# RWKV time mixing: products on VectorE instead of GpSimd, differences clipped by ReLU on ScalarE

### What is the reference?

```python
w = -jnp.exp(time_decay)
u = time_first

def step(carry, kv):
    aa, bb, pp = carry
    kt, vt = kv
    ww = u + kt
    p = jnp.maximum(pp, ww)
    e1 = jnp.exp(pp - p)
    e2 = jnp.exp(ww - p)
    out = (e1 * aa + e2 * vt) / (e1 * bb + e2)
    ww2 = pp + w
    p2 = jnp.maximum(ww2, kt)
    e1b = jnp.exp(ww2 - p2)
    e2b = jnp.exp(kt - p2)
    return ((e1b * aa + e2b * vt, e1b * bb + e2b, p2), out)
...
x = x + jnp.einsum('btd,de->bte', r * wkv, wo)
```

### What was edited?

The four differences, the three products with v or `num` and the last product leave GpSimd, which has no block in this phase any more. VectorE now makes two differences with a scalar (`lead` and `lead_now`) instead of `top`, and the four products. ScalarE makes the arguments of the exponentials from the two differences by four ReLUs into single tiles, and takes the exponentials with a scale of -1 and without the biases. The order of VectorE's sums is new.

```diff
--- before.py
+++ after.py
@@ -1822,17 +1822,18 @@
...
-        a_keep, a_new, p_keep, p_new, top = (pair(n) for n in ("a_keep", "a_new", "p_keep", "p_new", "top"))
+        lead, lead_now = pair("lead"), pair("lead_now")
+        a_keep, a_new, p_keep, p_new = (s.sb(n, [P, S]) for n in ("a_keep", "a_new", "p_keep", "p_new"))
...
@@ -1915,8 +1916,7 @@
             def take_k(b):
                 act.wait_ge(kvr_ready, 3 * b + 1)
                 if b >= 2:
-                    act.wait_ge(a_ready, b - 1)
-                    act.wait_ge(p_ready, b - 1)
+                    act.wait_ge(lead_ready, b - 1)
                 nc.scalar.activation(ks[b % 2][:, :], kvr[0][:, :], ACT.Copy).then_inc(k_ready, 1)
 
             def take_v(b):
@@ -1931,22 +1931,31 @@
                     act.wait_ge(fb_ready, b - 2)
                 nc.scalar.activation(rs[b % 3][:, :], kvr[2][:, :], ACT.Exp, scale=-1.0).then_inc(r_ready, 1)
 
+            def clip(b):
+                act.wait_ge(lead_ready, b + 1)
+                if b:
+                    act.wait_ge(f_ready, b)
+                x, now = lead[b % 2][:, :], lead_now[b % 2][:, :]
+                nc.scalar.activation(a_keep[:, :], x, ACT.Relu, scale=-1.0)
+                nc.scalar.activation(a_new[:, :], x, ACT.Relu)
+                nc.scalar.activation(p_keep[:, :], now, ACT.Relu)
+                nc.scalar.activation(p_new[:, :], now, ACT.Relu, scale=-1.0).then_inc(clipped, 1)
+
             def first_exps(b):
                 p = b % 2
-                act.wait_ge(a_ready, b + 1)
+                act.wait_ge(clipped, b + 1)
                 if b >= 2:
                     act.wait_ge(num_ready, b - 1)
-                nc.scalar.activation(e_keep[p][:, :], a_keep[p][:, :], ACT.Exp, bias=V("w"))
-                nc.scalar.activation(e_new[p][:, :], a_new[p][:, :], ACT.Exp).then_inc(e_ready, 1)
+                nc.scalar.activation(e_keep[p][:, :], a_keep[:, :], ACT.Exp, scale=-1.0)
+                nc.scalar.activation(e_new[p][:, :], a_new[:, :], ACT.Exp, scale=-1.0).then_inc(e_ready, 1)
 
             def second_exps(b):
                 p = b % 2
-                act.wait_ge(p_ready, b + 1)
                 if b >= 2:
                     act.wait_ge(fa_part, b - 1)
                     act.wait_ge(fb_ready, b - 1)
-                nc.scalar.activation(f_keep[p][:, :], p_keep[p][:, :], ACT.Exp)
-                nc.scalar.activation(f_new[p][:, :], p_new[p][:, :], ACT.Exp, bias=V("time_first")).then_inc(f_ready, 1)
+                nc.scalar.activation(f_keep[p][:, :], p_keep[:, :], ACT.Exp, scale=-1.0)
+                nc.scalar.activation(f_new[p][:, :], p_new[:, :], ACT.Exp, scale=-1.0).then_inc(f_ready, 1)
 
             nc.scalar.activation(decay[:, :], V("time_decay"), ACT.Exp).then_inc(decay_exp, 1)
             act.wait_ge(set_up, 3)
@@ -1955,53 +1964,7 @@
                 nc.scalar.activation(root[:, :], tmp[:, :], ACT.Sqrt, bias=eps[:, :]).then_inc(root_ready, 1)
             act.wait_ge(scaled, 1)
             for n in STEPS:
-                run(n, (scale, 4), (take_k, 2), (keep, 3), (first_exps, 1), (take_v, 2), (take_h, 3), (second_exps, 1), (take_r, 2))
-
-        @block.gpsimd
-        def _(pool):
-            tt = nc.gpsimd.tensor_tensor
-
-            def output(b):
-                pool.wait_ge(fa_ready, b + 1)
-                if b >= 2:
-                    pool.wait_ge(att_ready, b - 1)
-                tt(y[b % 2][:, :], fa[b % 2][:, :], inverse[b % 2][:, :], ALU.mult).then_inc(y_ready, 1)
-
-            def with_v(b):
-                p = b % 2
-                pool.wait_ge(e_ready, b + 1)
-                pool.wait_ge(v_ready, b + 1)
-                if b >= 2:
-                    pool.wait_ge(num_ready, b - 1)
-                tt(ev[p][:, :], e_new[p][:, :], vs[p][:, :], ALU.mult).then_inc(ev_ready, 1)
-                pool.wait_ge(f_ready, b + 1)
-                if b >= 2:
-                    pool.wait_ge(fa_ready, b - 1)
-                tt(fv[p][:, :], f_new[p][:, :], vs[p][:, :], ALU.mult).then_inc(fv_ready, 1)
-
-            def arguments(b):
-                p = b % 2
-                pool.wait_ge(peaked, b + 1)
-                if b >= 2:
-                    pool.wait_ge(e_ready, b - 1)
-                tt(a_keep[p][:, :], peak[p][:, 0:S], peak[p][:, 1:], ALU.subtract)
-                tt(a_new[p][:, :], ks[p][:, :], peak[p][:, 1:], ALU.subtract).then_inc(a_ready, 1)
-                pool.wait_ge(top_ready, b + 1)
-                if b >= 2:
-                    pool.wait_ge(f_ready, b - 1)
-                tt(p_keep[p][:, :], peak[p][:, 0:S], top[p][:, :], ALU.subtract)
-                tt(p_new[p][:, :], ks[p][:, :], top[p][:, :], ALU.subtract).then_inc(p_ready, 1)
-
-            def part_of_fa(b):
-                p = b % 2
-                pool.wait_ge(num_ready, b + 1)
-                pool.wait_ge(f_ready, b + 1)
-                if b >= 2:
-                    pool.wait_ge(y_ready, b - 1)
-                tt(fa[p][:, :], f_keep[p][:, :], num[:, 0:S], ALU.mult).then_inc(fa_part, 1)
-
-            for n in STEPS:
-                run(n, (output, -1), (with_v, 0), (arguments, 1), (part_of_fa, 0))
+                run(n, (scale, 4), (take_k, 2), (keep, 3), (clip, 1), (first_exps, 1), (take_v, 2), (take_h, 3), (second_exps, 1), (take_r, 2))
 
         @block.vector
         def _(dve):
@@ -2017,33 +1980,39 @@
                 p = b % 2
                 dve.wait_ge(k_ready, b + 1)
                 if b >= 2:
-                    dve.wait_ge(a_ready, b - 1)
-                    dve.wait_ge(p_ready, b - 1)
+                    dve.wait_ge(lead_ready, b - 1)
+                    dve.wait_ge(clipped, b - 1)
                 nc.vector.tensor_tensor_scan(peak[p][:, 1:], decay_row[:, :], ks[p][:, :], -1e38, ALU.add, ALU.max).then_inc(peaked, 1)
                 dve.wait_ge(peaked, b + 1)
-                stt(top[p][:, :], ks[p][:, :], V("time_first"), peak[p][:, 0:S], ALU.add, ALU.max).then_inc(top_ready, 1)
+                stt(lead_now[p][:, :], ks[p][:, :], V("time_first"), peak[p][:, 0:S], ALU.add, ALU.subtract)
+                stt(lead[p][:, :], peak[p][:, 0:S], V("w"), ks[p][:, :], ALU.add, ALU.subtract).then_inc(lead_ready, 1)
 
             def sums(b):
                 p = b % 2
                 dve.wait_ge(e_ready, b + 1)
                 nc.vector.tensor_tensor_scan(den[:, 1:], e_keep[p][:, :], e_new[p][:, :], 0.0, ALU.mult, ALU.add).then_inc(den_ready, 1)
+                dve.wait_ge(v_ready, b + 1)
+                tt(ev[p][:, :], e_new[p][:, :], vs[p][:, :], ALU.mult).then_inc(ev_ready, 1)
+                dve.wait_ge(f_ready, b + 1)
+                tt(fv[p][:, :], f_new[p][:, :], vs[p][:, :], ALU.mult).then_inc(fv_ready, 1)
+                dve.wait_ge(den_ready, b + 1)
+                link(tt(fb[p][:, :], f_keep[p][:, :], den[:, 0:S], ALU.mult))
                 dve.wait_ge(ev_ready, b + 1)
-                if b:
-                    dve.wait_ge(fa_part, b)
                 nc.vector.tensor_tensor_scan(num[:, 1:], e_keep[p][:, :], ev[p][:, :], 0.0, ALU.mult, ALU.add).then_inc(num_ready, 1)
-                dve.wait_ge(f_ready, b + 1)
-                dve.wait_ge(den_ready, b + 1)
-                if b >= 2:
-                    dve.wait_ge(y_ready, b - 1)
-                link(tt(fb[p][:, :], f_keep[p][:, :], den[:, 0:S], ALU.mult))
                 link(tt(fb[p][:, :], fb[p][:, :], f_new[p][:, :], ALU.add))
+                dve.wait_ge(num_ready, b + 1)
+                tt(fa[p][:, :], f_keep[p][:, :], num[:, 0:S], ALU.mult).then_inc(fa_part, 1)
                 dve.wait_ge(r_ready, b + 1)
                 stt(fb[p][:, :], rs[b % 3][:, :], 1.0, fb[p][:, :], ALU.add, ALU.mult).then_inc(fb_ready, 1)
-                dve.wait_ge(fb_ready, b + 1)
-                nc.vector.reciprocal(inverse[p][:, :], fb[p][:, :])
                 dve.wait_ge(fa_part, b + 1)
                 dve.wait_ge(fv_ready, b + 1)
                 tt(fa[p][:, :], fa[p][:, :], fv[p][:, :], ALU.add).then_inc(fa_ready, 1)
+                dve.wait_ge(fb_ready, b + 1)
+                link(nc.vector.reciprocal(inverse[p][:, :], fb[p][:, :]))
+                dve.wait_ge(fa_ready, b + 1)
+                if b >= 2:
+                    dve.wait_ge(att_ready, b - 1)
+                tt(y[p][:, :], fa[p][:, :], inverse[p][:, :], ALU.mult).then_inc(y_ready, 1)
 
             def add(b):
                 dve.wait_ge(att_ready, b + 1)
```

More of the change, by code:

```diff
@@ L1831, in rwkv_mix_phase @@
         (loaded, chain, w_ready, decay_exp, set_up, var_ready, root_ready, scaled, staged, kept, turned, h_ready, kvr_ready, k_ready,
-         v_ready, r_ready, peaked, top_ready, a_ready, p_ready, e_ready, f_ready, ev_ready, fv_ready, den_ready, num_ready, fa_part, fb_ready,
+         v_ready, r_ready, peaked, lead_ready, clipped, e_ready, f_ready, ev_ready, fv_ready, den_ready, num_ready, fa_part, fb_ready,
          fa_ready, y_ready, att_ready, added) = (s.sem(n) for n in (
```

(2 more changed lines are left out.)

### What does the profiler show before the change?

The page is one execution under the profiler, slowest core; times in us unless marked ns, Lnnn a source line. Parts: engine busy times, 40 slices in busy tenths (PEclk is TensorE's granted clock), DMA queues, the critical chain, the costliest instruction groups (busy, mean ns, idle before and its releaser), DMA issues. The chain is left out here.

```text
span 3990.9 us, 77367 instructions
## 1 busy us (share of the span) xinstructions
PE 3255.3 (82%) x26708; PEld 2516.8 (63%) x26708; DVE 2603.4 (65%) x6210; ACT 2150.2 (54%) x6836; POOL 1700.5 (43%) x1427
## 2 busy tenths in 40 slices
PE   3499999999999999999999873988725549459884
PEld 1287788878888787877888642766512237247663
DVE  5378888878888778788887447322139989663210
ACT  2377777777777777777776750322234449203221
POOL 0033333333333333333332210888738855128887
PEclk9799999999999999999999995988867769759987
DMA  1322232322233222223322212222320000302223
GB/s 47 89 71 71 72 81 76 77 71 71 72 78 79 76 71 71 71 72 77 81 76 55 67 50 71 40 40 41 41 54 0 0 9 27 110 14 40 41 41 36
DMA packets 512710, 232.21 MB, mean 58 GB/s; under 512 B 217938, under 2 KB 488146, under 8 KB 512339
## 3 DMA queue, kind: packets, MB, share of 16 engines
q1 hardware_dynamic: 467138, 193.72, 18.8%
q0 software_dynamic: 45056, 33.59, 6.1%
q10 hardware_dynamic: 144, 0.07, 0.0%
HBM read 149.44 MB, written 77.86 MB: 57 GB/s over the span
## 5 line engine op out<-in xcount | busy, mean ns | idle before, releaser
L903 POOL TENSOR_TENSOR gd_delta_d<-gd_delta,gd_end_decay 128x512 f32<-128x512 f32 x128 | 187.2, 1483 | 944.6 <-DVE gd_delta L1020 944.6
L627 PE MATMUL gd_W<-gd_w_all,gd_ht 128*128 128x512 f32 x512 | 267.8, 642 | 26.1 <-POOL gd_ht L891 18.7
L923 POOL TENSOR_TENSOR gd_v_s<-gd_v_s,gd_minus_root_k 128x512 f32<-128x512 f32 x128 | 130.4, 1039 | 327.2 <-DVE gd_minus_root_k L970 327.2
L954 DVE TENSOR_TENSOR_SCAN gd_decay<-gd_alpha,gd_four_ident 128x512 f32<-128x512 f32 x128 | 249.1, 1947 | 4.4 <-PEq L686 4.1
L627 PE MATMUL gd_Y<-gd_w_all,gd_ht 128*128 128x512 f32 x512 | 242.2, 595 | 2.7 <-ACT gd_v_s L771 2.7
L1644 POOL DMA_INDIRECT out_x<-moe2x_made,moe2x_token x128 | 211.6, 1653 | 40.8 <-issue 37.8
L1644 POOL DMA_INDIRECT moe_acc<-moex_made,moex_token x128 | 210.8, 1647 | 40.7 <-issue 37.8
L812 ACT ACTIVATE gd_sq_o<-gd_o 128x128 f32<-128x128 f32 x512 | 151.9, 297 | 117.4 <-DVE gd_o L1037 87.2
L1774 DVE TENSOR_TENSOR moe2x_biased<-moe2x_down,moe_b_all 128x512 f32<-128x512 f32 x32 | 22.1, 691 | 290.9 <-PE moe2x_down L1693 290.9
L1774 DVE TENSOR_TENSOR moex_biased<-moex_down,moe_b_all 128x512 f32<-128x512 f32 x32 | 22.1, 692 | 290.3 <-PE moex_down L1693 290.3
L1633 POOL DMA_INDIRECT m_X<-moe_rows,moex_token x128 | 131.6, 1028 | 171.1 <-DVE moex_token L1766 132.4
(11 more groups left out here) (452 smaller groups left out, 10030.4 us busy)
## 6 DMA issues: line engine op xcount, KB each, us to landing
gd_alpha<-alpha_dram SPq DMA_DIRECT2D x64, 512.0 KB, 3.6
neg_dram<-gd_neg_lt SPq DMA_DIRECT2D x128, 256.0 KB, 2.7
gd_inv<-inv_dram SPq DMA_DIRECT2D x64, 512.0 KB, 4.2
gd_inv_t<-inv_dram SPq DMA_DIRECT2D x64, 512.0 KB, 5.5
inv_dram<-gd_base_w SPq DMA_DIRECT2D x128, 64.0 KB, 2.6
gd_base_a<-neg_dram SPq DMA_DIRECT2D x64, 64.0 KB, 2.7
moe_rows<-ff_stage_g SPq DMA_DIRECT2D x16, 256.0 KB, 2.3
moe_acc<-m_X SPq DMA_DIRECT2D x1, 4096.0 KB
```

Of the source, the lines that this page charges most:

```text
L627: nc.tensor.matmul(bank[bank_of(name, g)][:, :], ht[:, :], w_all[:, n, g * 512:(g + 1) * 512], start=True, stop=True).then_inc(filled[bank ...
L903: tt(delta_d[g][:, :, :], delta[g][:, :, :], bc(end_decay[c % 2][:, g, :], P), ALU.mult).then_inc(made["delta_decayed"], 1)
L923: tt(v[:, :, :], v[:, :, :], bc(minus_root_k[:, g, :], P), ALU.mult).then_inc(made["v_scaled"], 1)
L954: nc.vector.tensor_tensor_scan(flat(decay[g]), alpha[:, g * 512:(g + 1) * 512], flat(four_ident), 0.0, ALU.mult, ALU.add).then_inc(made["s ...
```

### What were the times without the change?

| what | value |
|---|---|
| time, median of 3 runs | 4002.24 us (3997.16 to 4002.98) |
| the profiled execution's own time | 3992.64 us |
| its span | 3990.9 us |
| busy: PE, DVE, ACT, POOL | 82%, 65%, 54%, 43% |
| first scan of the phase's first batch starts at | 2970.68 us |
| its last addition to the residual starts at | 3245.33 us |

### Did it help?

Change in run time: -1.0%.

The changed kernel takes 3957.22 us (median of 4 runs, 3952.23 to 3957.94), the kernel before in the same comparison 3999.7 us (3992.05 to 4002.98): 42.5 us less. The ratio is 0.9897, with a 95% interval of 0.9884 to 0.9909. Of the 11.8 us between 3969 and 3957.22, 9.3 are the larger saving; the other 2.5 are the kernel before, which took 3999.7 us here and 4002.24 in the runs that the forecast started from.

A forecast was written before the change was run, and what follows sets the result against it. VectorE was taken to bound the kernel where the change acts. Saving 2.3 us over 16 batches, 37 us, less 2.4 for ReLUs and some 2 for first and last steps, gave about 33 us, to 3969 us, between 3960 and 3984.

The forecast's parts named there:

- That VectorE bounds the phase, before and after: Where the change acts, VectorE sets the pace, busy 178.5 of 180 us, and still bounds after the change.
- That GpSimd stretched VectorE's instructions: In the steps, contention with GpSimd lengthens VectorE's instructions, the scan 1.92 us against 1.22; the change removes it altogether.
- That moving the four products onto the bounding engine pays: VectorE gains four products and one difference, yet its step shortens, saving 2.3 us over 16 batches, 37 us.
- That the new step is 14.5 us: VectorE's step from scan to scan, added up at the short durations, takes 14.5 us against 16.87.
- That the ReLUs cost 2.4 us ahead of the first sums and fit under VectorE's step otherwise: Four ScalarE ReLUs at about 0.61 us delay the first sums by 2.4 us; later they fit under 14.5 us.
- That the first and last steps would save less: The phase's first and last steps were short already, which takes some 2 us off the saving.
- That the later phases only start earlier: The phases behind the changed one should only start earlier; no size of their own was given.
- The way to end slower: Stretch comes from ScalarE's or TensorE's traffic, step grows 8 us, time about 4130 us; chance of slower 0.03.

### Why was the prediction wrong in its size?

The main cause of the measured saving is the end of the contention between VectorE and GpSimd: VectorE's step fell from 16.87 to 13.87 us although it holds five instructions more. Of the 44.0 us by which the time-mixing phase became shorter, 45.3 us came in the sixteen sums, 1.7 us were given back between the first scan of the maxima and the first sums, and 0.4 us lie outside these two stretches.

By durations, the ten instructions of the old step were 6.1 us longer together than at their shortest, and that went; the four products and the difference that came take 3.5 us. The rest of the 3.00 us comes from more instructions that overlap with the next one, as told below.

**That VectorE bounds the phase, before and after: right.** It was busy for 178.5 of 180 us before and for 213.5 of 216 after.

**That GpSimd stretched VectorE's instructions: right.** With eight products a step added to the changed kernel on GpSimd, which nobody waits for, the step went from 13.87 to 22.19 us and the scan of the denominator from 1.22 to 2.28; with eight memsets in their place both stayed, at 13.86 and 1.22. The Trainium skill, SBUF — State Buffer, section Who interferes with whom, says that a VectorE instruction with two SBUF inputs contends with a GpSimd instruction that reads SBUF, and not with one that only writes; the two runs agree. The reciprocal, with one input, took 3.35 us in every kernel, in the one before also with a GpSimd product beside it. The forecast's own evidence was weaker than it took it for: it said that GpSimd did not compute beside the short instructions, but in the first steps of the kernel before it did, beside some of them:

```profile
2971.94 0.75 DVE L2024 SCALAR_TENSOR_TENSOR tm_top<-tm_k,rw_vec,tm_peak 128x512 f32<-128x512 f32 x1
2971.99 1.60 POOL L1987 TENSOR_TENSOR tm_a_keep<-tm_peak 128x512 f32<-128x512 f32 x1 [54.36 <-DVE tm_peak L2022]
```

What these two show is that VectorE's instruction, which started 0.05 us ahead, stayed short.

**That moving the four products onto the bounding engine pays: right.** With these back on GpSimd, and the sums in the old order that goes with it, the phase took 286.7 us, against 267.6 with all on VectorE and 311.6 before. The old order alone, with all on VectorE, took 273.4, so some 13 us remain for the products: in a step with them on GpSimd four of VectorE's other instructions were longer by 3.5 us together, and the four products on VectorE take 2.7.

**That the new step is 14.5 us: wrong, and this is the step that failed.** The forecast added up VectorE's durations to 14.54 us and set that against 16.87 us, which was measured from start to start. The sizes of the single instructions were right, even slightly low: the fifteen of the new step add up to 14.66 us. But from start to start the step is 13.87, so 0.67 less than forecast, since an instruction that doesn't wait for the one directly ahead starts about 0.08 us before that one's recorded end, and only one that does wait starts 0.03 us after it. The old step's durations add up to 17.22 us in the same way; here are those between its first scan (1.92 us) and the next, but for the reciprocal (3.35):

```profile
3062.85 1.58 DVE L2024 SCALAR_TENSOR_TENSOR tm_top<-tm_k,rw_vec,tm_peak 128x512 f32<-128x512 f32 x1
3064.35 2.28 DVE L2029 TENSOR_TENSOR_SCAN tm_den<-tm_e_keep,tm_e_new 128x512 f32<-128x512 f32 x1
3066.56 1.99 DVE L2033 TENSOR_TENSOR_SCAN tm_num<-tm_e_keep,tm_ev 128x512 f32<-128x512 f32 x1
3068.47 1.51 DVE L2038 TENSOR_TENSOR tm_fb<-tm_f_keep,tm_den 128x512 f32<-128x512 f32 x1
3070.01 1.64 DVE L2039 TENSOR_TENSOR tm_fb<-tm_fb,tm_f_new 128x512 f32<-128x512 f32 x1
3071.69 1.64 DVE L2041 SCALAR_TENSOR_TENSOR tm_fb<-tm_r,tm_fb 128x512 f32<-128x512 f32 x1
...
3076.63 0.63 DVE L2046 TENSOR_TENSOR tm_fa<-tm_fa,tm_fv 128x512 f32<-128x512 f32 x1
3077.18 0.68 DVE L2052 TENSOR_TENSOR m_X<-tm_att,m_X 128x512 f32<-128x512 f32 x1
```

An interval was compared with a sum of durations. Sum against sum would have given 17.22 - 14.54 = 2.68 us a step, which takes up 0.35 of the 0.67 us; the rest, 0.32, is the greater overlap in the new step (14.66 - 13.87 = 0.79 us against 17.22 - 16.87 = 0.35), less the 0.12 us by which the durations were low. The 0.67 us over sixteen batches are 10.7 us, which is what separates the forecast of 33 us from the phase's 44.0, but for 0.3 us. The new order of the sums is worth about 0.3 us of the step: with the old order, all on VectorE, the step took 14.17 us, 0.30 more, and the phase 5.8 us more. The Trainium skill, Perfetto Trace Analysis, section Optimizing Scalar/DVE Operations, says that the write-acknowledgement half of an instruction's overhead overlaps with the next instruction; the timeline shows an overlap of 0.08 us for each independent pair, but not what fills it.

**That the ReLUs cost 2.4 us ahead of the first sums and fit under VectorE's step otherwise: right, a little too dear.** The stretch from the first maxima to the first sums grew by 1.7 us. ScalarE was busy for 136.7 of 216 us after the change, and the last wait of VectorE for it in the phase was for the first batch, up to 2994.7 us.

**That the first and last steps would save less: held.** The sixteen sums saved 45.3 us, not 16 times 3.00 = 48, so 2.7 us less where the forecast had some 2. That this term was 0.7 us too small and the one for the ReLUs 0.7 us too large cancels by chance.

**That the later phases only start earlier: right.** They took 743.9 us before and 743.8 after.

**The way to end slower**, that the stretch comes from ScalarE or TensorE and five more long instructions make the step 8 us longer, did not come about: the longest scan of the maxima in the changed kernel is 1.227 us, while ScalarE and TensorE were busy for 136.7 and 122.6 of 216 us.

### What carries over to other kernels?

Where VectorE bounds and GpSimd works beside it on tiles, compare the shortest with the median duration of the same instruction: here the difference was what the help cost, and work taken off VectorE was worth less than the wait that it brought. When a new step is added up from durations, add up the old one from durations too, or count both from start to start. Count the pairs that overlap as well: here sum against sum would still have missed 0.32 of the 3.00 us a step. Put an independent instruction between two that depend on each other; with three more pairs that wait the step was 0.30 us longer.

### What did the runs show of the hardware beyond what was expected?

One 128x512 GpSimd product that falls beside VectorE's instructions with two tensor inputs cost VectorE 1.04 us on average where eight of them were added to each step; single instructions were longer by 0.70 (the scan of the maxima in the kernel before) to 1.10 us. Products, scans and operations with a scalar are alike in this: beside the eight added products VectorE's 128x512 product went from 0.67 to 1.69 us, its scan from 1.22 to 2.28, its operation with a scalar from 0.75 to 1.85. GpSimd's own products were longer there too, 1.71 us at the median against 1.26 at the shortest. Where the starts could be told apart, with the four products back on GpSimd, the one that started first ran on and the other one ended later: VectorE's product that started 0.16 us ahead of GpSimd's took 0.66 us, and the one behind it, which started inside GpSimd's, took 1.64 and ended 0.55 us after it. A 128x512 memset on GpSimd took 0.53 us and left the VectorE instructions beside it as short as without it.
